# Keeping the keys' turned rows in DRAM for the queries of a linear attention

**Trace summary.** How to read it: one execution, slowest core, us unless ns; L and a number is a source line. 1 busy time by engine, 2 the same in 40 slices (tenths; PEclk the granted TensorE clock), 3 DMA queues, 4 the chain that set the end, 5 groups by cost and what they waited for, 6 DMA issues and landing times. The chain is left out here.

```text
span 1604.0 us, 23600 instructions
## 1 busy us (share of the span) xinstructions
PE 1475.6 (92%) x8679; PEld 1216.3 (76%) x8679; DVE 1157.0 (72%) x2287; ACT 695.4 (43%) x1297; POOL 540.5 (34%) x529
## 2 busy tenths in 40 slices
PE   8887559999994799999998999999999999989997
PEld 7444458999993566666646888888887989979996
DVE  6576795774104887888647878787886888999995
ACT  1135124555553222222223333333347767767774
POOL 2412025555652222222310220000005555557666
PEclk9889679999997999999999999999999999999999
DMA  6547829999973111111014000000203000000001
GB/s 210 205 144 243 272 59 269 272 291 275 289 192 91 53 40 40 40 40 40 27 53 132 1 27 27 27 27 27 66 14 125 14 27 14 1 1 28 27 15 40
DMA packets 121538, 151.62 MB, mean 95 GB/s; under 512 B 13344, under 2 KB 89672, under 8 KB 120400
## 3 DMA queue, kind: packets, MB, share of 16 engines
q1 hardware_dynamic: 107632, 128.63, 24.5%
q0 software_dynamic: 9216, 12.59, 4.3%
q10 hardware_dynamic: 4576, 8.90, 1.6%
HBM read 116.50 MB, written 33.60 MB: 94 GB/s over the span
## 5 line engine op out<-in xcount | busy, mean ns | idle before, releaser
L2555 POOL TENSOR_TENSOR ff_hid_lo<-ff_hid,ff_hid_hi 128x512 fp32r<-128x512 f32 x128 | 173.6, 1359 | 160.4 <-ACT ff_hid_hi L2470 159.0
L1327 PE MATMUL h_ps<-xT,w 128*128 128x128 f32 x1536 | 204.1, 287 | 1.1 <-ACT xT L967 1.1
L1327 PEld LDWEIGHTS h_ps<-xT,w 128*128 128x128 f32 x1536 | 191.2, 199 | 9.5 <-issue 9.5
L2807 PE MATMUL ff_down<-ff_w_hi,ff_hid_hi 128*128 128x256 f32 x512 | 146.5, 286 | 7.0 <-POOL ff_hid_lo L2555 4.5
L2808 PE MATMUL ff_down<-ff_w_lo,ff_hid_hi 128*128 128x256 f32 x512 | 144.9, 283 | 0.0
L2809 PE MATMUL ff_down<-ff_w_hi,ff_hid_lo 128*128 128x256 f32 x512 | 144.9, 283 | 0.0
L1441 PE MATMUL k_ring<-w_hi,hT_hi 128*128 128x512 f32 x256 | 118.8, 464 | 9.6 <-DVE hT_lo L1653 3.7
L1877 PE MATMUL k_acc<-wide_rows,hk 128*128 128x512 f32 x256 | 119.7, 599 | 2.5 <-ACT wide_rows L1807 2.5
L1158 DVE TENSOR_TENSOR yT<-yT_ps,b2T 128x256 f32<-128x256 f32 x48 | 20.4, 425 | 133.2 <-PE yT_ps L1341 131.0
L2253 PE MATMUL q_out_ps<-kv_sums,wide_rows 128*128 128x256 f32 x512 | 115.5, 379 | 0.0
L1441 PE MATMUL q_ring<-w_hi,hT_hi 128*128 128x512 f32 x256 | 108.8, 425 | 4.7 <-PEq L99 2.7
(11 more groups left out here) (468 smaller groups left out, 3519.9 us busy)
## 6 DMA issues: line engine op xcount, KB each, us to landing
w<-in_L_ffn_W_dram SPq DMA_DIRECT2D x48, 1024.0 KB, 5.9
w<-in_L_ffn_W_dram SPq DMA_DIRECT2D x48, 256.0 KB, 8.2
expert_sum_dram<-f_zero SPq DMA_DIRECT2D x8, 1024.0 KB, 14.9
x<-in_L_attn_x_dram SPq DMA_DIRECT2D x4, 1024.0 KB, 12.6
h_dram<-hg SPq DMA_DIRECT2D x8, 512.0 KB, 3.7
h_dram<-hk SPq DMA_DIRECT2D x8, 512.0 KB, 5.9
hq<-h_dram SPq DMA_DIRECT2D x8, 512.0 KB, 4.3
y_dram<-hq SPq DMA_DIRECT2D x8, 512.0 KB, 2.9
```

What stands on the lines that cost most here:

```text
L1327: last = pe.matmul(h_ps[:, e % 2, s * KD + c, :], w1[:, ring_slot(e % RING), s, k, c::KD], xT[:, e % 2, k, :], start=(k == 0), stop=(k == ...
L2555: pool.tensor_tensor(hid_lo[:, m % PARTS, :], hid[:, m % WHOLES, :], hid_hi[:, m % PARTS, :].bitcast(F32), ALU.subtract).then_inc(part_low, 1)
L2807: pe.matmul(into, hid_hi[:, m % PARTS, tile], high[:, c, :], start=(c == 0 and j % 2 == 0), stop=False)
```

**Timings so far.**

- time, median of 3 runs: 1602.79 us (1597.62 to 1605.09)
- the profiled execution: 1605.74 us, span 1604.0 us
- TensorE busy: 1475.6 us (92%)
- VectorE busy: 1157.0 us (72%)
- ScalarE busy: 695.4 us (43%)
- DMA: 151.62 MB, mean 95 GB/s
- store of a group's h from the key stage, 512 KB: 5.9 us from issue to landing
- load of a group's h in the query stage, 512 KB: 4.3 us from issue to landing

**Reference program.**

```python
q = jnp.einsum('bnd,dhk->bnhk', x, Wq)
k = jnp.einsum('bnd,dhk->bnhk', x, Wk)
v = jnp.einsum('bnd,dhk->bnhk', x, Wv)
qf = _softmax_kernel_feats(q, proj, True)     # exp(q.proj - |q|^2/2 - row maximum) + eps
kf = _softmax_kernel_feats(k, proj, False)    # the same with one maximum over all keys
kv = jnp.einsum('bnhm,bnhd->bhmd', kf, v)
num = jnp.einsum('bnhm,bhmd->bnhd', qf, kv)
den = jnp.einsum('bnhm,bhm->bnh', qf, jnp.sum(kf, axis=1))
attn_out = jnp.einsum('bnhd,hdo->bno', num / den[..., None], Wo)
...                                           # then two networks on the rows
```

**Modification.** The key stage stores both parts of each turned group to a new DRAM tensor `hT_dram` (8 x 2 x 512 KB). Its last turn is gone; instead group 0 is loaded back into buffer 0 of `hT` after its last use by the keys. The query stage loads groups 1 to 7 in place of turning them: group 1 ahead of the rows h, each later group once the buffer's last scores are done. The uses "turn" of the query ring and the last one of the key ring are left out, with all that ScalarE and VectorE did for them. The rows h are now loaded in the order 0, 1, 2, and VectorE waits for each group of them where it adds the output.

```diff
 # key_ring_order
-        if n + 2 < NG or n + 1 == NG:
-            order.append(("turn", min(n + 2, NG)))
+        if n + 2 < NG:
+            order.append(("turn", n + 2))
 # performer_keys, SyncE
                     if n >= 2:
                         sp.wait_ge(dash_done, (n - 1) * G)
+                        sp.wait_ge(hT_out[n % 2], 32 * (n // 2))
                     sp.dma_start(landing(n), rows(g.expert_sums[1])).then_inc(second_in[n % 2], 16)
+
+                def keep_turned(n):
+                    if n:
+                        sp.wait_ge(turn_low, n)
+                    else:
+                        sp.wait_ge(tile_low, G)
+                    for i in range(2):
+                        sp.dma_start(f.hT_dram[n, i], hT[i][:, n % 2].bitcast(F32)).then_inc(hT_out[n % 2], 16)
...
                     sp.dma_start(f.h_dram[n * GT:(n + 1) * GT, :].rearrange("(t p) d -> p t d", p=P), hk[:, n % KV_RING]).then_inc(h_out[n % KV_RING], 16)
-                sp.wait_ge(sums_done, NG - KV_RING + 1)
-                sp.wait_ge(h_out[NG % KV_RING], 16 * (NG // KV_RING))
-                sp.dma_start(hk[:, NG % KV_RING], f.h_dram[0:GT, :].rearrange("(t p) d -> p t d", p=P)).then_inc(rows_in, 16)
+                    keep_turned(n)
+                sp.wait_ge(dash_done, (NG - 1) * G)
+                sp.wait_ge(hT_out[0], 32 * (NG // 2))
+                for i in range(2):
+                    sp.dma_start(hT[i][:, 0].bitcast(F32), f.hT_dram[0, i]).then_inc(next_hT_in, 16)
...
+                sp.wait_ge(hT_out[1], 32 * (NG // 2))
+                sp.wait_ge(next_hT_in, 32)
 # performer_keys, TensorE (and turned_high(NG), turned_low(NG) on ScalarE and VectorE)
                     if n + 2 < NG:
                         turn(n + 2)
-                    elif n + 1 == NG:
-                        turn(NG)
 # query_ring_order
-            if i % G == TURN_STEP and i + G < NT:
-                order.append(("turn", i // G + 1))
 # performer_queries, SyncE
+                def load_turned(n):
+                    if n >= 2:
+                        sp.wait_ge(dash_done, (n - 1) * G)
+                    for i in range(2):
+                        sp.dma_start(hT[i][:, n % 2].bitcast(F32), f.hT_dram[n, i]).then_inc(hT_in[n % 2], 16)
...
-                for n in (1, 0, 2):
+                load_turned(1)
+                for n in range(HQ):
                     load(n)
...
                 for n in range(NG):
+                    if n + 2 < NG:
+                        load_turned(n + 2)
                     sp.wait_ge(finished, (n + 1) * G)
 # performer_queries, VectorE (turned_low is gone, and turned_high on ScalarE)
-                    if i == 0:
-                        dve.wait_ge(h_in[0], 16)
+                    if i % G == 0:
+                        dve.wait_ge(h_in[i // G % HQ], 16 * (i // G // HQ + 1))
 # performer_queries, TensorE (turn is gone)
                     if n and i % G == 0:
-                        pe.wait_ge(turn_low, n)
+                        pe.wait_ge(hT_in[n % 2], 32 * ((n + 1) // 2))
...
-                        if i % G == TURN_STEP and i + G < NT:
-                            turn(i // G + 1)
```

More of the change, by code:

```diff
@@ L1435 @@
 Q_AHEAD = 2
-TURN_STEP = G - 2
 def split_products(pe, out, x, w, cols, start, stop):
@@ L1506, in performer_keys @@
             mk.sem("k_total_used"))
-        own, next_in, rows_in = mk.sem("k_dve"), mk.sem("qw_in"), mk.sem("q_rows_in")
+        own, next_in = mk.sem("k_dve"), mk.sem("qw_in")
+        hT_out, next_hT_in = [mk.sem("k_hT_out0"), mk.sem("k_hT_out1")], mk.sem("q_first_hT_in")
         peak_turned, peak_rowed, peak_spread = mk.sem("k_peak_turned"), mk.sem("k_peak_rowed"), mk.sem("k_peak_spread")
@@ L1747, in _ @@
                             weights_low(i, next_raw)
-                        turned_low(NG)
                         continue
@@ L1787, in turned_high @@
                         out, rows = hT[0][:, n % 2, k, :], slot(use["turn", n])[:, k * GT:(k + 1) * GT]
[L1788 to L1791, removed]
+                        last = act.activation(out, rows, ACT.Copy, accum_out=f.h_sum[:, n, k:k + 1])
                     last.then_inc(turn_high, 1)
@@ L1831, in _ @@
                     act.activation(w[i][0][:], next_raw[i], ACT.Copy).then_inc(w_high, 1)
-                turned_high(NG)
             @block.tensor
@@ L1848, in turn @@
                     u = use["turn", n]
[L1849 to L1852, removed]
+                    pe.wait_ge(h_ready, n)
                     take(u)
@@ L1969, in performer_queries @@
         h_in, y_out = [mk.sem(f"q_h_in{i}") for i in range(HQ)], f.y_out
-        turned, turn_high, turn_low = mk.sem("q_turned"), mk.sem("q_turn_high"), mk.sem("q_turn_low")
+        hT_in = [mk.sem("q_hT_in0"), mk.sem("q_hT_in1")]
         query_done, squared, dash_done, shifted, exp_done = (mk.sem("query_done"), mk.sem("query_squared"), mk.sem("q_dash_done"),
@@ L1984, in performer_queries @@
                                                                mk.sem("q_net_high"), mk.sem("q_net_low"))
-        freed = {"turn": turn_low, "query": squared, "dash": shifted, "kv": kv_ready, "out": kv_out_ready}
+        freed = {"query": squared, "dash": shifted, "kv": kv_ready, "out": kv_out_ready}
         by_head = lambda ap: ap.rearrange("p (h m) -> p h m", h=H)
@@ L2034, in _ @@
                 v = Steps(dve, own)
[L2036 to L2040, removed]
                 def scale_sums(b):
@@ L2119, in _ @@
                         shift(i)
-                        if i % G == TURN_STEP and i + G < NT:
-                            turned_low(i // G + 1)
                     if s >= 0 and s % TB == TB - 4 and s // TB + 1 < B:
@@ L2137, in _ @@
             def _(act):
-                def turned_high(n):
-                    act.wait_ge(turned, n)
-                    act.activation(hT[0][:, n % 2], slot(use["turn", n]).rearrange("p (k n) -> p k n", k=KD), ACT.Copy).then_inc(turn_high, 1)
                 def square(i):
@@ L2195, in _ @@
                         cross(s)
-                    if i % G == TURN_STEP and i + G < NT:
-                        turned_high(i // G + 1)
                     for b in range(B):
@@ L2219, in take @@
                         kind, i = order[u - 2]
[L2220 to L2230, removed]
+                        pe.wait_ge(freed[kind], i + 1)
                 def project(kind, i, done):
@@ L2336, in performer @@
         f.h_dram = nc.dram_tensor("h1_dram", (T, D), F32, kind="Internal").ap()
+        f.hT_dram = nc.dram_tensor("hT_dram", (NG, 2, P, KD, GT), F32, kind="Internal").ap()
         f.y_out = [keep.sem(f"q_y_out{i}") for i in range(HQ)]
```

**Outcome.** The edit saved 0.60% of the run time.

The changed kernel takes 1593.35 us (median of 15 runs, 1591.25 to 1598.37) against 1602.85 us for the kernel before in the same rounds: a ratio of 0.9940, with a 95% interval of 0.9929 to 0.9951. That is 9.6 us, between 7.9 and 11.4 us (1602.85 times one minus the ratio and its bounds). The forecast was 1594 us and 8.5 us.

The account below looks back on a forecast made before the run. TensorE was taken to bound the query stage, busy for all 44 us of a stretch. Savings of 5.6 + 1.9 + 1.0 = 8.5 us were to bring 1602.8 us to about 1594 us, range 1588 to 1601.

Parts of the forecast that it names:

- Eight transposes: Query stage, TensorE: the eight transposes that turn the features were taken to cost about 0.8 us.
- seven turnings: Query stage, on the path through TensorE alone: leaving them out was to give back 5.6 us.
- The first turning: Query stage: the projection behind it stood 1.91 us for the scores' bank; without the turn, 1.9 us was to be saved.
- The keys' last turn: End of the key stage, in TensorE's chain: leaving it out was to save 1.0 us.
- not to set the pace: Query stage: ScalarE's copy and VectorE's subtraction go too, but neither engine bounds; VectorE has 12 of 44 us to spare.
- The 16 MB of added transfers: 8 MB of stores and 8 MB of loads; queries' loads start some four tiles ahead and should hide.
- The landing of the expert sums: Key stage: queued ahead of each 1 MB store, it should be in time for VectorE's take-up 9 us after issue.
- the slower outcome of 1618 us: Key stage: stores delay the expert sums' landing some 8 us, costing 24 us over six groups; slower by over 0.5%: 0.08.
- The first group's load: Key stage's end: it waits for transfers said to be issued 30 us earlier.

**Why the prediction was right, with one term too small.**

The main cause is that TensorE no longer turns the queries' rows, in a stage where TensorE is the bound: the query stage took 343.7 us before and 333.6 us after. With the 56 transposes put back alone, outside the ring of PSUM banks, it took 340.0 us. With the transposes and their places in the ring put back, so all of TensorE's share but nothing of the other engines', it took 345.4 us, an estimated 3.4 us of it from two stretches at half clock, and the whole kernel 1599.91 us, against 1592.16 us for the changed kernel in the same rounds.

- Eight transposes were put at 0.8 us and seven turnings at 5.6 us. The mechanism was right and the size a little small: a tile with a turning took 10.71 us against 9.80 us without, so 0.91 us, and the seven put back alone lengthened the stage by 6.4 us. The 0.8 us had been read as the distance from the transposes' start to the start of the projection behind them. That distance held where a projection follows (0.79 us), but the projection then ran 0.1 us longer; where output products follow, as they do in six of the seven places, the distance was 0.87 us. The 0.91 us lie midway between the 0.79 us and the busy time of 1.03 us that eight transposes show, so neither reading was the cost. The Trainium skill, Perfetto Trace Analysis, section "Identifying the Most-Contended Engine", warns that busy time of matmuls misleads because they are pipelined, and prefers the achieved share of peak and the busy share of weight loads. This case agrees on the busy time: in a stretch of 44 us of queries it was 44.00 us before and after, though 0.91 us had gone from each turning; the weight loads, 38.1 and 38.2 us, did not show it either.
- The first turning was said to make the projection behind it stand for 1.91 us. Right: the wait is gone in the changed kernel. With nothing but empty places kept in the fixed order in which TensorE takes its two PSUM banks, it was back, 2.88 us long since no transposes filled part of it, at the first place and at none of the six later ones.
- The keys' last turn was put at 1.0 us of TensorE's chain. It does stand there: from the last group's sums to the first query product 22.73 us became 21.71 us. The closeness of 1.02 to 1.0 us is in part luck. The 1.0 us was the busy time, while the distance from the turn's start to the next start was 0.87 us, and in the seven traces without that turn the stretch took 21.65 to 21.88 us, so 0.85 to 1.08 us less. The traces at 21.88 us are those whose half clock begins behind the wait ahead of these sums, as it did before (at 823.3 us, the sums at 823.19 us); in the changed kernel's profile it began at 818.9 us, 0.3 us ahead of the sums. So 0.85 us is the better measure. No run put this turn back.
- VectorE and ScalarE were said not to set the pace. Right: with their copies and subtractions put back alone, seven times 1.06 and 1.22 us, the query stage stayed at 333.6 us and the ratio was 0.9946. Nor did TensorE wait for that work before: its waits in the query stage's trace were 2.73, 2.36 and 1.91 us, none of them for the copy or the subtraction.
- The 16 MB of added transfers were said to hide. Right: six groups of the key stage took 215.29 us before, after, and with the transfers left out, and the query stage took 333.6 and 333.5 us with and without them. The landing of the expert sums, the one feared for, took 5.1 us before and 5.4 and 5.2 us in two traces of the changed kernel, with 3.6 us to spare (594.01 - 585.00 - 5.4, the take-up less the issue and the landing), so the slower outcome of 1618 us did not come. The first group's load, said to be issued 30 us ahead of the stage's end, was issued at 776.46 us, 64 us ahead of the first query product (840.89).

The terms as measured, 6.4 + 1.9 + 0.85 to 1.0 us, make 9.2 to 9.3 us, beside 9.6 us (7.9 to 11.4) by the ratio of the times. The transposes were put 0.8 us too low in the sum of 8.5 us, and the keys' turn up to 0.15 us too high.

What the prediction left out is the clock. In the profiled execution of before TensorE was granted 0.50 of its clock from 847.2 to 850.6 us, just after the query stage began:

```profile
847.20:850.60 3.40, 3.40 (x10) 2.63 (x9) 2.70 (x6) 0.45 (x2) 0.00 (x0) 0.50 0.85 316
```

From the first query product to the first product of the second tile's scores there are 10.11 us there (845.92 to 856.03) and 8.52 us after (840.89 to 849.41), where the clock was full. So 1.6 us of the 10.1 us between the two traces of the stage are the clock's. The other 8.5 us are the seven turnings with the wait (6.4 + 1.9 us by the runs). How much of the 9.6 us in the times is the clock's is open, as the stretches are known for the profiled executions only. Whether the change itself makes such stretches rarer is open: all three traces in which places for turned rows stood in the order of the PSUM banks (the kernel before, the empty places, all of TensorE's share put back) show one or two in the query stage, and the five without show none, but two of the four stretches began ahead of the first such place.

One size is open too. The transposes put back alone returned 3.5 us by the ratio of the times, give or take 2.6 us, where their stage shows 6.4 us in the trace.

**What to carry to other kernels.**

Where one engine is the bound and another path is idle, a result that is computed twice can be stored and loaded in place of the second computation. What it is worth is what the bound engine's own chain shortens by, not the sum over all engines that took part. Read that chain from a start ahead of the removed work to a start behind the next piece of work, as the distance to the very next start gave 0.79 of 0.91 us here. The transfers were free in a case where the landing ahead of them had 3.6 us of slack; no run here took that slack away. In a ring of few buffers in a fixed order, look also at what the use behind the removed one waits for: an empty place alone cost a wait of 2.88 us.

**What the runs showed of the hardware.**

Keeping only empty places in the ring made the kernel 5.0 us slower by its times, give or take 3.3 us, though the wait it brings is 2.88 us. In its trace TensorE's granted clock fell from full speed, 2.4 GHz, to half, 1.2 GHz, at 872.2 us, near the end of that wait, and stayed there for 6.8 us; the stage as a whole lost 6.0 us, so the half clock cost about 3.1 us on top of the wait (an estimate: 6.0 - 2.88). With transposes in the place the wait was 1.91 us and a stretch of 3.4 us at half clock began at 873.8 us, right behind it. In the profile of before, whose wait was also 1.91 us and ended at 877.87 us, none followed. The other two stretches in the query stage came behind waits too, of 2.73 us ahead of the first query product (before) and 2.38 us in the middle of the first tiles (TensorE's share put back); the other traces have waits of the same length in the same two places and no half clock behind them. A wait of 2.5 us ahead of the keys' last sums, right behind two short matmul groups of 0.38 us each, came with 3.4 us at half clock in all eight traces, starting between 0.4 us before the wait's end and 0.4 us after it. So a short wait on TensorE can cost about twice its length, 6.0 us for 2.88 us, and does not always. The Trainium skill, TensorE: Matmul & The Clock Gate, section "HAM oscillation — how this bites in real kernels", tells of such a return to half clock after idle gaps. This case agrees that idleness comes first: the waits that were followed by half clock in the query stage were 1.91 to 2.88 us long.
